# Mixer output: constants formed during the convolution, batch 0's root on GpSimd, its one-hot chain moved ahead

## The diff under test

The constants (`w_out`, the bf16 parts of the bias, the gate's bias and the slot bases, the shifted triangle) are loaded and formed in the block of the convolution, on SyncE and GpSimd. For batch 0 alone, the reciprocal root is one power on GpSimd, VectorE normalizes the first half of the tiles and ScalarE the second, TensorE does the transposes and logits of batch 0 before the projection of batch 1, and VectorE does its one-hot right after the variance of batch 1 and its slots at the end of that step.

```diff
+class OutConstants:
+    def __init__(self, nc, ctx):
...
+    def load(self, sp, ins):
+        sp.dma_start(self.w_out[:], ins["L0_attn_a_w_out"]).then_inc(self.landed, 16)
+        sp.dma_start(self.vec[:, 0:D], row_to_all(ins["L0_attn_a_b_out"], D)).then_inc(self.landed, 16)
+
+    def form(self, pool, keep):
+        c = Chain(pool, self.formed)
+        part, vec, rest = self.part, self.vec, self.rest
+        c.step(pool.memset(self.ones3[:], 0.0))
+        c.step(pool.memset(self.bias3[:], 0.0))
+        c.step(pool.memset(self.small3[:], 0.0))
+        c.step(pool.tensor_scalar(self.trix[:], keep["tables"]["tri16"][:], 1.0, None, ALU.subtract))
+        c.step(pool.tensor_copy(vec[:, D:D + NE], keep["gatew"]["gate_b"][:]))
+        c.step(pool.tensor_copy(vec[:, D + NE:D + 2 * NE], keep["tables"]["slot"][:, 0:NE]))
+        pool.wait_ge(self.landed, 32)
+        c.wait()
+        c.link(pool.tensor_copy(part[0][:], vec[:]))
+        c.link(pool.tensor_tensor(rest[:], vec[:], part[0][:], ALU.subtract))
+        c.link(pool.tensor_copy(part[1][:], rest[:]))
+        c.link(pool.tensor_tensor(part[2][:], rest[:], part[1][:], ALU.subtract))
+        for k in range(3):
+            row = slice(32 * k, 32 * k + 1)
+            c.step(pool.memset(self.ones3[row], 1.0))
+            c.step(pool.tensor_copy(self.bias3[row], part[k][row, 0:D].unsqueeze(1).broadcast_to([1, TB // 2, D])))
+            c.step(pool.tensor_copy(self.small3[row], part[k][row, D:D + 2 * NE].unsqueeze(1).broadcast_to([1, TB, 2 * NE])))
+        c.wait()
...
         def _(pool):
-            pool.memset(ones3[:], 0.0).then_inc(filled, 1)
-            pool.memset(bias3[:], 0.0).then_inc(filled, 1)
-            pool.memset(small3[:], 0.0).then_inc(filled, 1)
+            pool.memset(power[:], -0.5).then_inc(filled, 1)
...
+            pool.wait_ge(var_ready, 1)
+            pool.tensor_tensor(rows_of(0)[:, :, C_RSTD], sm[:, 2, :], power[:].broadcast_to([P, N]), ALU.pow).then_inc(root_ready, 2)
             for b in range(B):
                 send(b, range(N))
...
             for b in range(B):
-                root(b)
+                if b:
+                    root(b)
                 norm(b)
-                if b:
+                if b > 1:
                     exps(b - 1)
                 columns(b)
+                if b == 0:
+                    exps(0)
             exps(B - 1)
...
                 for h in range(2):
-                    pe.wait_ge(xn_ready, 2 * b + h + 1)
+                    pe.wait_ge(xn_ready, 2 * b + h + 1 if b else 2)
...
             transpose_y(0)
-            pe.wait_ge(w_landed, 32)
-            pe.wait_ge(filled, 9)
-            pe.wait_ge(parts_ready, 7)
             project(0)
             transpose_y(1)
-            for b in range(B):
+            transpose_x(0)
+            logits(0)
+            project(1)
+            transpose_y(2)
+            counts(0)
+            for b in range(1, B):
                 if b + 1 < B:
                     project(b + 1)
-                if b:
+                if b > 1:
                     counts(b - 1)
                 transpose_x(b)
...
+            def first_norm():
+                dve.wait_ge(nm_ready, 1)
+                for j in range(HF):
+                    last = nc.vector.tensor_scalar(XN[:, j, :], rows_of(0)[:, j, 0:D], rows_of(0)[:, j, C_RSTD:C_RSTD + 1],
+                                                   sm[:, 3, j:j + 1], ALU.mult, ALU.add)
+                last.then_inc(xn_ready, 1)
...
             for b in range(B):
                 rows(b, c)
-                if b >= 2:
+                if b >= 3:
                     slot_rows(b - 2, c)
                 variance(b, c)
+                if b == 0:
+                    refine(0, c)
+                    first_norm()
+                if b == 1:
+                    one_hot(0, c)
                 if b + 1 < B:
                     gate_y(b + 1)
-                refine(b, c)
                 if b:
+                    refine(b, c)
+                if b == 1:
+                    slot_rows(0, c)
+                elif b:
                     one_hot(b - 1, c)
             slot_rows(B - 2, c)
             one_hot(B - 1, c)
...
+            @block.gpsimd
+            def _(pool):
+                made.form(pool, keep)
+
             @block.sync
             def _(sp):
+                made.load(sp, ins)
                 for g in range(PRE, NG):
```

More of the change, by code:

```diff
@@ L331, in pool_send @@
                                     oob_is_err=False).then_inc(self.sent[par], 16)
+class OutConstants:
+    def __init__(self, nc, ctx):
+        sb = lambda n, s, d=F32: ctx.enter_context(nc.sbuf_tensor("oc_" + n, s, d, side="right"))
+        self.w_out, self.vec, self.rest = sb("w_out", [P, D]), sb("vec", [P, D + 2 * NE]), sb("rest", [P, D + 2 * NE])
+        self.part = [sb(f"part{k}", [P, D + 2 * NE], BF16) for k in range(3)]
+        self.ones3, self.bias3, self.small3 = sb("ones3", [P, P], BF16), sb("bias3", [P, TB // 2, D], BF16), sb("small3", [P, TB, 2 * NE], BF16)
+        self.trix = sb("trix", [P, P], BF16)
+        self.landed, self.formed = (ctx.enter_context(nc.semaphore("oc_" + n)) for n in ("landed", "formed"))
+    def load(self, sp, ins):
[22 more added lines that the diff above has]
+        c.wait()
 def build_mixer_out(nc, ins, scr, keep, loads):
@@ L346, in build_mixer_out @@
         ps = lambda n, s: ctx.enter_context(nc.psum_tensor("o_" + n, s, F32))
[L347 to L351, removed]
+        made = keep["made"]
+        w_out, ones3, bias3, small3 = made.w_out, made.ones3, made.bias3, made.small3
+        power = sb("power", [P, 1])
+        trix = made.trix
         R = sb("rows", [P, NT, ROW])
@@ L359, in build_mixer_out @@
         pL, pC = (p[:, 0:N * NE].rearrange("p (j e) -> p j e", e=NE) for p in (pL, pC))
-        (w_landed, filled, parts_ready, z_ps, z_ready, o_ps, rows_ready, chain, var_ready, root_ready, nm_ready, xn_ready, xt_ps, xt_ready,
+        (filled, z_ps, z_ready, o_ps, rows_ready, chain, var_ready, root_ready, nm_ready, xn_ready, xt_ps, xt_ready,
          lg_ps, expin, exped, onehot, count_ps, slots_ready, sent, stored) = (sem(x) for x in (
-             "w_landed filled parts_ready z_ps z_ready o_ps rows_ready chain var_ready root_ready nm_ready xn_ready xt_ps xt_ready "
+             "filled z_ps z_ready o_ps rows_ready chain var_ready root_ready nm_ready xn_ready xt_ps xt_ready "
              "lg_ps expin exped onehot count_ps slots_ready sent stored").split())
@@ L372, in _ @@
         def _(sp):
-            sp.dma_start(w_out[:], ins["L0_attn_a_w_out"]).then_inc(w_landed, 16)
-            sp.dma_start(vec[:, 0:D], row_to_all(ins["L0_attn_a_b_out"], D)).then_inc(w_landed, 16)
             for b in range(2):
@@ L388, in _ @@
         def _(pool):
-            pool.memset(ones3[:], 0.0).then_inc(filled, 1)
-            pool.memset(bias3[:], 0.0).then_inc(filled, 1)
-            pool.memset(small3[:], 0.0).then_inc(filled, 1)
+            pool.memset(power[:], -0.5).then_inc(filled, 1)
             pool.memset(oh[:], 0.0).then_inc(filled, 1)
             pool.memset(keepers[:], 1.0).then_inc(filled, 1)
[L394 to L397, removed]
+            pool.wait_ge(filled, 3)
             pool.memset(keepers[:, :, 0:1], 0.0).then_inc(filled, 1)
@@ L421, in norm @@
                 act.wait_ge(nm_ready, b + 1)
-                for h in range(2):
+                for h in range(0 if b else 1, 2):
                     for j in range(HF * h, HF * h + HF):
@@ L518, in _, with tables @@
         def _(dve):
[L519 to L524, removed]
-                nc.vector.tensor_copy(R[:, :, C_TOK].bitcast(I32), t["token"][:])
[L526 to L540, removed]
+            def tables():
+                nc.vector.tensor_copy(R[:, :, C_TOK].bitcast(I32), t["token"][:])
             def gate_y(b):
@@ L580, in refine @@
                 dve.wait_ge(root_ready, 2 * b + 2)
-                c.link(nc.vector.tensor_tensor(t2, y0, y0, ALU.mult))
-                c.link(nc.vector.scalar_tensor_tensor(t2, t2, -0.5, var, ALU.mult, ALU.mult))
-                c.link(nc.vector.scalar_tensor_tensor(rstd, t2, 1.5, y0, ALU.add, ALU.mult))
                 if b:
+                    c.link(nc.vector.tensor_tensor(t2, y0, y0, ALU.mult))
+                    c.link(nc.vector.scalar_tensor_tensor(t2, t2, -0.5, var, ALU.mult, ALU.mult))
+                    c.link(nc.vector.scalar_tensor_tensor(rstd, t2, 1.5, y0, ALU.add, ALU.mult))
                     dve.wait_ge(xn_ready, 2 * b)
                 nc.vector.scalar_tensor_tensor(sm[:, 3, :], total, -0.5, rstd, ALU.mult, ALU.mult).then_inc(nm_ready, 1)
+            def first_norm():
[4 more added lines that the diff above has]
+                last.then_inc(xn_ready, 1)
             top, first = sm[:, 5, :], sm[:, 6, :]
@@ L614, in slot_rows @@
                 nc.vector.tensor_tensor(idx[:, N * b:N * b + N], over, at, ALU.add).then_inc(slots_ready, 1)
```

(19 more changed lines are left out.)

## What the kernel has to compute

```python
x = u                                    # 8 x 1024 x 128
x = x + hyena(layernorm(x))              # projections, short and long convolution, gate, @ w_out + b_out
x = x + moe(layernorm(x))                # 16 experts, capacity 512, top 1
x = x + min_gru_block(layernorm(x))
x = x + moe(layernorm(x))

# the stage of this case: the end of hyena and the routing of the first moe
out = (v * x0).transpose(0, 2, 1) @ w_out + b_out
x = x + out
xn = (x - mean) / sqrt(var + 1e-5)
score = softmax(xn @ Wg + bg); gate = max(score); idx = argmax(score)
pos = running count of the tokens of each expert (in token order)
keep = pos < cap                         # each kept token's row goes to slot idx * cap + pos
```

## Where the time went without the edit

| | before |
|---|---|
| median of three runs | 1171.9 us |
| profiled execution | 1168.58 us, span 1166.8 us |
| busy: TensorE / VectorE / ScalarE / GpSimd | 988.1 / 912.8 / 687.7 / 409.1 us |
| first and last indirect store of the stage, start | 242.1 and 323.5 us |
| one such store, median; pause between two | 0.972 us; 0.30 us |
| last matmul of the convolution ends | 207.5 us |
| granted TensorE clock, 200-210, 210-220, 220-230, 230-240, 240-250 us | 0.83, 0.53, 0.78, 0.90, 0.59 |

### One profiled run, no edit

How to read it: one execution, slowest core, us unless ns; L and a number is a source line. 1 busy time by engine, 2 the same in 40 slices (tenths; PEclk the granted TensorE clock), 3 DMA queues, 4 the chain that set the end, 5 groups by cost and what they waited for, 6 DMA issues and landing times. The chain is left out here.

```text
span 1166.8 us, 21208 instructions
## 1 busy us (share of the span) xinstructions
PE 988.1 (85%) x6702; PEld 822.7 (71%) x6702; DVE 912.8 (78%) x2512; ACT 687.7 (59%) x1190; POOL 409.1 (35%) x374
## 2 busy tenths in 40 slices
PE   3999686687259992999999999999999999349995
PEld 2889686676247771788888888888888888237773
DVE  5887889588359995757888888888888977649994
ACT  1655662377259993665555565555555564139993
POOL 1323200057700003232434445444344333314767
PEclk9999888788579997899999999999999999669997
DMA  5569998632153343101011111101111100252231
GB/s 140 114 150 205 164 186 153 194 115 93 47 195 101 117 135 134 41 17 28 15 41 43 43 45 43 39 14 38 38 38 41 34 22 22 68 179 84 89 100 38
DMA packets 120045, 99.20 MB, mean 85 GB/s; under 512 B 8677, under 2 KB 104869, under 8 KB 119992
## 3 DMA queue, kind: packets, MB, share of 16 engines
q1 hardware_dynamic: 110572, 84.65, 28.5%
q0 software_dynamic: 8192, 12.71, 3.8%
q10 hardware_dynamic: 1228, 1.19, 0.3%
HBM read 64.20 MB, written 38.67 MB: 88 GB/s over the span
## 5 line engine op out<-in xcount | busy, mean ns | idle before, releaser
L1756 POOL TENSOR_TENSOR b_sf<-b_h,b_sk 128x512 f32<-128x512 f32 x64 | 88.0, 1375 | 244.1 <-DVE b_h L2008 244.1
L1795 PE MATMUL b_pH<-b_xih,b_Wh_high 128*128 128x512 f32 x256 | 103.8, 406 | 0.0
L1506 DVE TENSOR_TENSOR e_htl<-e_hf,e_hth 128x512 fp32r<-128x512 f32 x128 | 86.1, 688 | 19.9 <-ACT e_hth L1455 19.8
L1795 PE MATMUL b_pH<-b_xih,b_Wh_low 128*128 128x512 f32 x256 | 100.3, 392 | 0.0
L1795 PE MATMUL b_pZ<-b_xih,b_Wz_high 128*128 128x512 f32 x256 | 100.0, 391 | 0.0
L1795 PE MATMUL b_pZ<-b_xih,b_Wz_low 128*128 128x512 f32 x256 | 99.8, 390 | 0.0
L1795 PE MATMUL b_pH<-b_xil,b_Wh_high 128*128 128x512 f32 x256 | 99.8, 390 | 0.0
L1795 PE MATMUL b_pZ<-b_xil,b_Wz_high 128*128 128x512 f32 x256 | 99.6, 389 | 0.0
L1454 ACT ACTIVATE e_hf<-e_pH,cols 128x512 f32<-128x512 f32 x128 | 93.4, 730 | 6.4 <-PE e_pH L1384 6.2
L1370 POOL DMA_INDIRECT out<-e_o,e_token x64 | 74.9, 1171 | 60.0 <-DVE e_o L1517 43.8
L1924 ACT ACTIVATE b_z<-b_pZ,b_bz 128x512 f32<-128x512 f32 x64 | 44.2, 691 | 85.1 <-PE b_pZ L1795 78.2
(11 more groups left out here) (307 smaller groups left out, 2888.8 us busy)
## 6 DMA issues: line engine op xcount, KB each, us to landing
toep<-filt_rows SPq DMA_DIRECT2D x8, 1408.0 KB, 13.8
slots<-empty SPq DMA_DIRECT2D x8, 1056.0 KB, 14.1
w1f<-in_L_ffn_W SPq DMA_DIRECT2D x32, 256.0 KB, 2.9
w2f<-in_L_ffn_W SPq DMA_DIRECT2D x32, 256.0 KB, 2.8
e_rows<-slots SPq DMA_DIRECT2D x2, 3696.0 KB, 14.0
toep<-filt_rows SPq DMA_DIRECT2D x8, 736.0 KB, 9.9
U<-in_L_attn_a_u SPq DMA_DIRECT2D x8, 512.0 KB, 4.3
o_rows<-in_L_attn_a_u SPq DMA_DIRECT2D x8, 512.0 KB, 4.8
```

What stands on the lines that cost most here:

```text
L1506: nc.vector.tensor_tensor(HT[1][:, par, k, :], HF[:, k, :], f32(HT[0][:, par, k, :]), ALU.subtract).then_inc(h_low, 1)
L1756: pool.tensor_tensor(SF[:, m, :], H[:, par, m, :], SK[:, par, m, :], ALU.add).then_inc(s_done, 1)
L1795: last = pe.matmul(dst, w[i], x[j], start=start and n == 0, stop=stop and n == len(PARTS) - 1)
```

## Measured

The edit hardly moved the run time (+0.18%).

The changed kernel takes 1172.16 us (median of 20 runs, 1169.63 to 1175.51 us), the kernel before 1170.34 us in the same comparison (20 runs). The ratio is 1.0018, 95% interval 1.0010 to 1.0026: the change costs 1.2 to 3.0 us. The profiled execution spans 1172.6 us.

The account below looks back on a forecast made before the run. The end was taken to follow the start of VectorE's steady loop, GpSimd and VectorE being in balance. Gains and delays summed to -0.7 to +2.6 us, likeliest +1.5 us; forecast 1173.2 us, range 1169.5 to 1176.2 us.

Parts of the forecast that it names:

- some 5 us won by batch 0's scale: Batch 0 on VectorE: earlier first rows and the root on GpSimd win some 5 us by the first scale.
- batch 1's rows behind the logits: TensorE, batch 0's logits ahead of batch 1's projection: batch 1's rows wait for both, beginning about 229.5 us, not 226.75 us.
- VectorE's steady loop: VectorE's repeating work per batch, about 10.4 us, starting at 236.4 us with batch 2's rows; the end follows that start.
- held by the landing of u: Stage start: first rows at about 214.7 us in place of 218.6 us, waiting for u to land.
- the prediction's way to 1169 us: Strongest other way: TensorE stays at full clock, u lands sooner, loop starts at 235.5 us, giving 1169 us; faster had chance 0.20.
- the whole ScalarE way: Batch 0's root by ScalarE and its refinement, put at 2.6 us against about 1.64 us on GpSimd.
- the prediction's case of 2 us later at the slots: Batch 1's slots come about 2 us later with logits 3.5 us and projection 4.2 us; at full clock about 1 us earlier.
- the 0.3 us: Convolution: the loads moved into it may cost it 0.3 us.

## Looking back

### Why the prediction was right

The forecast was 1173.2 us from 1171.9 us, +1.3 us (the sum ahead of it says +1.5 us), with a range of 1169.5 to 1176.2 us. The measured change is +1.8 us (1172.16 us against 1170.34 us, 20 runs each, ratio 1.0018, interval 1.0010 to 1.0026).

**The main cause.** The change holds a gain and a loss that nearly cancel. Early constants, with the root of batch 0 on GpSimd and half of its norm on VectorE, bring the first batch forward; with these alone, and the order of all engines as before, the kernel takes 1163.67 us against 1171.21 us, ratio 0.9933 or 7.8 us less. The new order gives back about 9.9 us (from ratio 0.9933 to 1.0018). With the logits of batch 0 ahead of batch 1's projection on TensorE, VectorE stands idle for 7.04 us until that projection, where it waited 1.10 us before. TensorE's order is enough for that: with it as changed, and VectorE's and ScalarE's order as before, the idle time is 8.23 us and the ratio 1.0037. With the projection of batch 1 first again, VectorE's gate of batch 1 moved with it and the rest of the new order kept, the wait is 0.47 us and the ratio 0.9965. The prediction named both sides, some 5 us won by batch 0's scale and then batch 1's rows behind the logits.

**What sets the end was named rightly.** The prediction said that the end follows VectorE's steady loop and not the first store, since GpSimd, at 10.3 us a batch, and VectorE, at 10.4 us a batch, are in balance. In each of the eight profiled kernels (the two, and six variants with parts of the change put back or added) the last store starts 72.0 to 72.3 us after the end instruction of batch 1's slots, while the first store stands anywhere from 81.5 us to 85.4 us ahead of the last one. The clearest pair: the changed kernel starts its stores 2.8 us earlier in the stage than before, and its last store starts 0.5 us later (115.6 against 115.0 us). GpSimd spends the lead in one pause of 3.37 us after batch 0.

**The gain of the early constants was sized too small.** The prediction let the first rows start 6.2 us into the stage, "held by the landing of u", against 10.1 us before. They start 3.9 us into the stage. SyncE's rows show it, before and then changed: the load of batch 2's u waits until batch 0's has landed.

```profile
209.36 1.06 SPq L376 DMA_DIRECT2D o_rows<-in_L_attn_a_u  x2
...
215.46 10.70 SPq L380 DMA_DIRECT2D o_rows<-in_L_attn_a_u  x6
```

```profile
212.16 1.02 SPq L412 DMA_DIRECT2D o_rows<-in_L_attn_a_u  x2
...
215.86 10.59 SPq L416 DMA_DIRECT2D o_rows<-in_L_attn_a_u  x6
```

Batch 0's u landed 3.7 us after its issue, where it took 6.1 us before. That the loads of `w_out` and the bias, which were issued ahead of it before, made the difference is likely and was not tried by itself. So u landed sooner, one of the two conditions of the prediction's way to 1169 us, while the other (TensorE at its full clock) did not come. With the constants alone the kernel is 0.49% faster (1165.24 against 1171.21 us).

**The root's own time was right, what it saves was not.** 1.64 us was read from the same shape elsewhere, and 1.67 us was measured. But the prediction set it against 2.6 us for the whole ScalarE way. From the variance's last instruction to the scale behind the root 2.05 us pass in the changed kernel (219.84 to 221.89 us) and 2.57 us before, so the root saves 0.5 us and not 1.0 us. At the end the root and the half norm are worth little: in the order of before, the medians with and without them differ by 1.6 us, within their intervals, and in the traces 1.0 us of this lies ahead of the first rows, where neither has run yet.

**The loss of the order was sized too small as well.** Counted from the stage's start the prediction had batch 1's rows at 21.0 us, the rows of batch 2 at 32.0 us and batch 1's slots 2 us later than before; measured are 19.3 us, 29.7 us and 0.6 us later. All three came sooner since the chain began 2.3 us sooner than thought. From the first rows to batch 1's rows it took longer than predicted, 15.4 us and not 14.8 us. The steps in it were right: TensorE idle for some 6 us (5.89 us measured), then 3.5 us for the logits (3.54 us), at the lower of the two levels of the clock. In the prediction's terms some 5 us won and slots 2 us later make a loss of 7 us. The traces show batch 1's slots at 43.0 us before, at 35.9 us with the constants and the root in the old order, and at 43.6 us in the changed kernel: 7.1 us won and 7.7 us lost. Both terms were too small, and that cancels in part.

**The number owes something to luck.** The lower clock was the prediction's case of 2 us later at the slots, and the trace shows 0.6 us. That the whole kernel is 1.8 us slower, near the +1.3 us forecast, comes mostly from time that the stage's rows do not show.

**The clock.** The granted clock was 0.50 from 223 to 231 us, where the logits of batch 0 and the projection of batch 1 ran. Rows at the upper level show 1.91 us for such logits, 1.05 us for half such a projection, 1.04 us for eight transposes and 0.38 us for the bias's product; here they took 3.54, 1.91, 1.97 and 0.63 us. So by these rows the lower level costs at most 1.6 + 0.9 + 0.9 + 0.3 = 3.7 us of the 7.04 us of idle time, an estimate that takes nothing as overlapped; the rest is order. The Trainium skill, page "TensorE: Matmul & The Clock Gate", section "HAM oscillation — how this bites in real kernels", says that waits between groups of matmuls bring the clock down again and again; the changed kernel's trace agrees: its clock went from 1.00 to 0.83 and 0.50 in and behind a pause of 5.89 us. With 42 extra transposes in that pause (4.75 us of work, at clock 1.00), which left 1.30 us of it, the clock fell too, to 0.56 between 223 and 225 us, in a stretch in which TensorE was busy throughout. So shortening that pause did not keep the clock up, and why it fell there is open. What the order would cost at the upper level throughout has not been measured.

**The convolution pays nothing that can be measured.** The prediction put 0.3 us on it. The kernel of before that forms the constants there and doesn't use them has ratio 0.9999 (0.9988 to 1.0011), which leaves room for the 0.3 us and for nothing above 1.3 us. From VectorE's first copy in the block to the start of the stage took 76.5 us before and 77.5 us in the changed kernel, but between 75.1 and 77.7 us in the six other kernels that form them, with a mean of 76.3 us. So the 1 us more of this one execution is within what such kernels vary by, and need not be an effect of the change.

**What stays open.** The stage explains 0.5 us of the 1.2 to 3.0 us. The spans of the two profiled executions differ by 5.8 us: 2.7 us ahead of the convolution's block, 1.0 us in it, 0.5 us in the stage and 1.6 us behind the last store. Over the eight kernels the convolution alone varies by more than 2 us and the time behind the last store from 843.3 to 846.7 us, so no single trace can place the rest. The order's cost has the same gap: 9.9 us by the ratios, 7.4 us by the last store in the traces. What the lower clock has of it is not separated either.

### What to carry to other kernels

Before a first result is brought forward, ask which engine paces the results that follow: where consumer and producer need the same time per batch, as here (10.3 and 10.4 us), the end follows the producer's loop, and an early first item comes back as a pause. Putting one batch's chain ahead of the next batch's independent work saves latency for one and leaves the pacing engine idle for the other, so look at what that engine does next. When a change does several things, time each alone: here a gain of two thirds of a per cent lay hidden under a reordering that took it all.

### What the runs showed of the hardware

GpSimd's small operations can take many times their length while VectorE copies f16 tiles. Beside the convolution's copies, the same one-partition memset took 0.20 us or 3.04 us. The timeline of the changed kernel, GpSimd:

```profile
155.36 2.99 POOL L369 COPY oc_small<-oc_part 1x256 bf16<-1x256 bf16 x1
158.41 0.20 POOL L367 MEMSET oc_ones<- 1x128 bf16 x1
158.66 0.60 POOL L368 COPY oc_bias<-oc_part 1x512 bf16<-1x512 bf16 x1
159.21 0.39 POOL L369 COPY oc_small<-oc_part 1x256 bf16<-1x256 bf16 x1
159.66 3.04 POOL L367 MEMSET oc_ones<- 1x128 bf16 x1
162.76 3.12 POOL L368 COPY oc_bias<-oc_part 1x512 bf16<-1x512 bf16 x1
```

VectorE in the same stretch:

```profile
159.38 3.18 DVE L708 COPY toep<-toep 32x11264 f16<-32x11264 f16 x1 [1.28 <-DMA toep<-filt_rows]
162.59 2.82 DVE L710 COPY toep<-toep 64x10240 f16<-64x10240 f16 x1
165.44 3.39 DVE L708 COPY toep<-toep 32x11264 f16<-32x11264 f16 x1
```

The three short ones start where VectorE waits, between 158.1 and 159.4 us; each of the long ones about spans one of VectorE's copies. VectorE's own copies grow by 0.4 us at most: those of 64 partitions have a median of 2823 ns and a longest of 3221 ns, where the longest of before was 2824 ns. The Trainium skill, page "SBUF — State Buffer", section "Who interferes with whom", says that a VectorE copy in a mode that uses two ports and a GpSimd operation shut each other out: the first to issue has the shared ports for its whole instruction, and the other waits. The trace agrees: the memset that started at 159.66 us, behind VectorE's copy of 159.38 us, ended at 162.70 us, 0.14 us after that copy. In which mode the copies ran no row shows. The 19 operations had some 75 us of convolution to fit in, and forming the constants there without using them left the time as it was (ratio 0.9999, 0.9988 to 1.0011).
